# Five stages of an audio tower: GpSimd's work in the ternary network goes to VectorE, ScalarE and TensorE, and each norm's first two groups are made a stage earlier

## The chip, the cores and the metric

The kernel runs on 1 core of one Trainium2 chip. The metric is the device time of one execution in microseconds, the median of the runs of a kernel.

## The reference

Input are 16 samples. After a patch embedding there are 128 tokens of 256 channels a sample (2048 tokens), which go through four layers of an attention-like block and a feed-forward block with a residual sum each. The change touches five blocks in a row. Cut to what they compute:

```python
# L0_attn, its last part: exact gelu network
x = x + gelu(layernorm(x) @ fc1_w + fc1_b) @ fc2_w + fc2_b            # 256 -> 1024 -> 256
# L0_ffn: ternary weights
h = h + relu(norm(h) @ q(W1).T + b1) @ q(W2).T + b2
# L1_attn: gated sum
q, k, v = split(norm(h) @ Wqkv + bqkv)                                # q and k scaled to length 1
h = h + (q * sum_tokens(k * v)) @ Wout + bout
# L1_ffn: ternary weights, mean and variance over the 1024 hidden channels
u = gelu(norm(h) @ Wq(W_fc).T)
mu = mean(u); var = mean((u - mu) ** 2)
h = h + ((u - mu) * rsqrt(var + 1e-5) * ln_w + ln_b) @ Wq(W_proj).T
# L2_attn: attention with rotary positions, starts with norm(h) and q, k, v
```

`norm` is a layernorm over the 256 channels of a token, without gain and bias except in L0_attn.

## The kernel before, in words

Channels lie on the 128 partitions, in two chunks (`CC` = 2); tokens are the free dimension, in four groups (`NG` = 4) of `G` = 512. The program is a row of stages (`Stage`). In each, five engines run written-out programs, which wait for each other at semaphores; at its end all engines meet. No stage starts before all of the one in front is done. `k.h` is the residual stream, `k.x` the normed tokens.

**A norm** of one group is a job of the class `Norm` (L239). GpSimd adds the two chunks (`pair`, L254), TensorE multiplies the sum by a matrix of 1/256 for the mean (L260), VectorE subtracts (`centre`, L265), ScalarE squares (L270), TensorE sums for the variance (L277), ScalarE takes ln and exp(-x/2) (`root`, L285 and L287), VectorE multiplies (`scale`, L295). One bank of PSUM holds the mean, one the variance, so a job's mean waits for the `centre` of the job in front, its variance for that job's ln.

**Stage A and B** are `normed_mlp` (L423), A with float32 operands and gelu, B (`bitnet_ffn`, L1020) with `split=True`. Step n of 32 stands for chunk m of 8 of the hidden layer in group g; `raise_` makes it, `lower(n - 8)` multiplies a finished one by the second layer. With `split`, both operands are cut in three bf16 parts (high, middle, low) since the ternary weights are exact in bf16: `x_high`, `x_rest`, `x_middle`, `x_low` for a group of x, and `high`, `rests`, `middle`, `low` for a hidden chunk, in turn on ScalarE and VectorE. The norm of group 0 stands ahead of the loops, that of group g + 1 at m = 1 and m = 3 of group g. In the last steps VectorE also makes the ternary weights of the network after it.

**Stage C** is `gated_sum` (L1029), one time step t for a group: its norm at t, its six products at t + 1, its output product at t + 2. Its weights are loaded by a DMA that is issued when the stage starts.

**Stage D** is `absmean_ffn` (L1182). As B, with a second norm over the hidden layer inside. Chunk n is made at step n (`raise_`, L1223); after a group's eight, TensorE sums four pairs of chunks for the mean (`hidden_mean`, L1247, steps 9, 17, 25, 33), ScalarE negates it (`minus`, L1301), VectorE adds it to each chunk (`centre`, L1370), makes the high part with the gain (`high`, L1377) and the rest (L1384), ScalarE the middle part and the square (L1305, L1311), and TensorE multiplies twelve steps behind (`lower`, L1236). The pairs of chunks, the low part and the pairs of squares are GpSimd's (L1455, L1464, L1460). The variance (`hidden_var`, L1257) takes four products of paired squares at steps 20, 28 and 36 and at the end; then come ln and exp (`deviation`, L1325) and `finish` (L1416, L1420), which scales the product and adds it to `h`. Each engine's order is written by hand:

```python
for n in range(MEAN, NSTEP + VAR - HC):           # VectorE
    centre(n - MEAN)
    high(n - MEAN - 1), rests(n - MEAN - 1)
    ...
for n in range(NSTEP + MEAN + 4):                 # GpSimd
    low(n - MEAN - 2)
    pair_hidden(...)
    pair_squares(...)
```

**Stage E** is the part of `rope_attention` that `attention_front` (L1572) makes: norm of group t at time step t, products, rotation at t + 1. Two loads of weights are issued at its start, and before its products TensorE waits for both.

## Time and profile before

| what | us |
|---|---|
| median of 3 runs | 2532.06 (2531.36 to 2541.46) |
| the profiled execution's own time | 2531.57 |
| its span in the trace | 2528.7 |
| TensorE busy | 1919.6 (76%) |
| TensorE loading weights | 1056.8 (42%) |
| VectorE busy | 1440.3 (57%) |
| ScalarE busy | 1224.8 (48%) |
| GpSimd busy | 692.8 (27%) |

The shares are means over many stages with different limits, and the table tells little on the five of this change, which cover 271 to about 900 us. To read them one cuts the span at the changes of stage, and takes busy time and waits from each piece. TensorE's granted clock over the whole span was 0.865 of full speed.

### The profile page before, as it was taken

Reading aid. Unit: us, or ns where it says so; the run is one execution under the profiler, and the core shown is the slowest. Engines: PE = TensorE matmul, PEld = TensorE weight load, DVE = VectorE, ACT = ScalarE, POOL = GpSimd, SP = SyncE. Lnnn points to the kernel's source line nnn. Section 1 sums busy time; section 2 is a strip of 40 time slices with the busy share of each in tenths; the row PEclk is TensorE's granted clock in tenths of the full one; section 3 lists DMA queues with packets and bytes.
Section 4 is the critical chain, followed back from the end, with each engine's and each line's share of the span. In section 5 each row is a group of like instructions: output and inputs, shape, how many; then the busy total and the mean of one; then the engine's idle time right before and its main releaser. Section 6 shows DMA issues by size and latency. Waiting matters only on the chain. (4 is left out here: it accounts for less than half of the span.)

```text
span 2528.7 us, 27020 instructions
## 1 busy us (share of the span) xinstructions
PE 1919.6 (76%) x8000; PEld 1056.8 (42%) x8042; DVE 1440.3 (57%) x2326; ACT 1224.8 (48%) x2901; POOL 692.8 (27%) x528
## 2 busy tenths in 40 slices
PE   5694796987786889879934999543559998995487
PEld 3253342433332445335432666321425555554165
DVE  4346324643587378459740111378758888887434
ACT  3563323743553378329611122145557877785223
POOL 1010000011365332233223111100029887870000
PEclk8897898998898989999956999756659999996797
DMA  2000000000001200000022332200023020100201
GB/s 97 0 0 0 33 0 34 1 17 0 1 0 47 121 1 2 0 1 1 1 92 72 109 124 81 101 1 0 1 44 72 24 65 30 38 1 1 86 1 33
DMA packets 23499, 84.25 MB, mean 33 GB/s; under 512 B 3927, under 2 KB 7512, under 8 KB 18920
## 3 DMA queue, kind: packets, MB, share of 16 engines
q1 hardware_dynamic: 19448, 70.41, 8.3%
q0 software_dynamic: 3072, 8.46, 0.9%
q10 hardware_dynamic: 866, 3.95, 0.4%
q8 instruction: 62, 1.02, 0.2%
q14 instruction: 51, 0.42, 0.1%
HBM read 63.58 MB, written 19.22 MB: 33 GB/s over the span
## 5 line engine op out<-in xcount | busy, mean ns | idle before, releaser
L2710 PE MATMUL banks<-dbl,consts 128*128 128x512 f32 x512 | 244.6, 601 | 2.1 <-ACT a L2761 1.2
L2810 DVE TENSOR_TENSOR_SCAN hid<-banks,hid 128x1024 f32<-128x1024 f32 x86 | 196.5, 2285 | 22.1 <-ACT banks L2744 14.3
L2754 ACT ACTIVATE dbl<-banks,dbn 128x256 f32<-128x256 f32 x384 | 154.7, 477 | 86.9 <-PE banks L2701 86.9
L1930 ACT ACTIVATE hid<-banks,neg 128x128 f32<-128x128 f32 x512 | 180.8, 399 | 26.2 <-DVE neg L1954 25.4
L2701 PE MATMUL banks<-consts,hid 128*128 128x128 f32 x688 | 101.4, 284 | 41.0 <-DVE hid L2810 23.7
L2240 ACT ACTIVATE hid<-banks,vecs 128x512 f32<-128x512 f32 x64 | 44.0, 687 | 178.0 <-PE banks L2210 178.0
L1930 ACT ACTIVATION_READ_ACCUMULATOR hid<-banks,neg 128x1 f32 x512 | 121.8, 239 | 0.0
L2701 PEld LDWEIGHTS banks<-consts,hid 128*128 128x128 f32 x688 | 81.8, 144 | 95.4 <-DVE hid L2810 51.9
L2710 PEld LDWEIGHTS banks<-dbl,consts 128*128 128x128 f32 x512 | 89.0, 194 | 66.9 <-issue 63.2
L2210 PE MATMUL banks<-a,w 128*128 128x512 f32 x256 | 112.7, 599 | 1.3 <-DVE a L2250 1.3
L2220 PE MATMUL banks<-w,hid 128*128 128x256 f32 x512 | 112.6, 381 | 0.8 <-ACT hid L2240 0.8
L254 POOL TENSOR_TENSOR x<-h 128x512 f32<-128x512 f32 x20 | 25.0, 1264 | 291.4 <-POOLq L64 259.4
L2220 PEld LDWEIGHTS banks<-w,hid 128*128 128x128 f32 x512 | 96.6, 190 | 15.4 <-ACT hid L2240 1.6
L2810 DVE TENSOR_TENSOR_SCAN weights<-banks,weights 128x1024 f32<-128x1024 f32 x42 | 96.0, 2285 | 9.2 <-ACT banks L2744 9.2
L2795 POOL TENSOR_TENSOR hid<-inv,x 128x1024 f32<-128x1024 f32 x42 | 98.5, 2361 | 9.6 <-PE banks L2701 8.0
L2250 DVE COPY a<-banks 128x1024 f32<-128x1024 f32 x8 | 9.8, 1224 | 145.9 <-PE banks L2199 145.9
L502 ACT ACTIVATE hid<-banks,vecs 128x512 f32<-128x512 f32 x64 | 43.7, 684 | 97.2 <-PE banks L473 61.2
L2295 POOL DMA_INDIRECT rows_back<-d,dest x32 | 30.7, 958 | 215.6 <-DVE d L2279 210.7
L1954 DVE TENSOR_REDUCE neg<-banks 128x8 f32<-128x1024 f32 x64 | 78.4, 1224 | 17.0 <-PE banks L1875 12.3
L2744 ACT ACTIVATE banks<-a,A 128x508 f32<-128x508 f32 x128 | 83.5, 698 | 5.3 <-DVE banks L2829 5.3
L2744 ACT ACTIVATE banks<-b,A 128x508 f32<-128x508 f32 x128 | 83.7, 699 | 0.0
L1965 DVE COPY hid<-banks 128x512 f32<-128x512 f32 x128 | 81.8, 680 | 0.5 <-PE banks L1886 0.5
(503 smaller groups left out, 4609.2 us busy)
## 6 DMA issues: line engine op xcount, KB each, us to landing
w<-in_moe SPq DMA_DIRECT2D x16, 1024.0 KB, 7.4
x<-b_rows SPq DMA_DIRECT2D x32, 256.0 KB, 3.1
c<-rows_in SPq DMA_DIRECT2D x8, 520.0 KB, 9.0
weights<-in_L_ffn SPq DMA_DIRECT2D x1, 4104.0 KB, 13.4
b<-in_L_ffn SPq DMA_DIRECT2D x2, 2048.0 KB, 8.3
rows_in<-c SPq DMA_DIRECT2D x2, 2048.0 KB, 9.8
rows_back<-c SPq DMA_DIRECT2D x2, 2048.0 KB, 18.4
scale<-b_rows SPq DMA_DIRECT2D x16, 256.0 KB, 3.3
```

Source lines behind the costliest of these rows:

```text
L1930: ins = nc.scalar.activation(e[:, c, h * N:(h + 1) * N], src[:, h], ACT.Exp, bias=neg[:, c, h:h + 1], accum_out=tot[:, c, h:h + 1])
L1954: nc.vector.tensor_reduce(neg[:, c], score_banks(c), AX.X, ALU.max, negate=True).then_inc(s["max_ready"], 1)
L1965: nc.vector.tensor_copy(pt[:, c, j * G:(j + 1) * G], ps[4 + j]).then_inc(s["p_copied"], 1)
L2210: mm = nc.tensor.matmul(ps[2 + m % 4], w1[e % 2][:, c, m * P:(m + 1) * P], xT[e % 2][:, c], start=c == 0, stop=c == CC - 1)
L2220: mm = nc.tensor.matmul(dst, hid[:, m, q * P:(q + 1) * P], w2[e % 2][:, m], start=m == 0, stop=m == HC - 1)
L2240: nc.scalar.activation(hid[:, m], ps[2 + m % 4], ACT.Gelu, bias=bias).then_inc(s["hidden_ready"], 1)
L2701: mm = nc.tensor.transpose(hT[a][:, o:o + P], H[i % NH][:, c, at:at + N], k.const("ident"))
L2710: mm = nc.tensor.matmul(yT[a], k.const("ident"), zT[i % 2][:, 2 * a:2 * a + 2].rearrange("p b m -> p (b m)"), start=n == 0, stop=n == ST - 1)
L2744: ins = nc.scalar.activation(t(dA[i % 2][:, c]), t(groups(delta[ch], g)), ACT.Exp, scale=A[:, ch * ST + n:ch * ST + n + 1])
L2754: ins = nc.scalar.activation(zT[i % 2][:, b], hT[u][:, t * C:(t + 1) * C], ACT.Copy, scale=dbn[:, g * BG + b, ST + n:ST + n + 1])
L2795: v.tensor_tensor(H[i % NH], dx[q % NP], wide(b_wide[n]), ALU.mult).then_inc(s["input_ready"], 1)
L2810: v.tensor_tensor_scan(fold(h), fold(dA[i % 2]), fold(h), 0.0, ALU.mult, ALU.add).then_inc(s["scanned"], 1)
```

## The change

Every stage after A is entered with the normed tokens of groups 0 and 1 already in `x` (`DONE = 2`). The stage in front makes them, as two more norm jobs (their index in `x` is `(g + 1) % NG`), once its own `finish` has written these groups of `h`: GpSimd waits for that and makes the pair, the other engines do the rest at the steps of the following group. A, which is entered as before, has six norm jobs, B, C and D have four (two of their own and two for the next stage), E has two. In D, besides:

- `high` goes from VectorE to ScalarE, the gain as the activation's scale.
- `low` and `pair_hidden` go from GpSimd to VectorE.
- `pair_squares` is gone: `hidden_var` multiplies all eight squares, eight products where four were.
- GpSimd has only the four pairs of the norm jobs.

```diff
 # normed_mlp, TensorE (A and B)
-                    if m == 0:
-                        pe.wait_ge(s["x_low"] if split else s["normed"], g + 1 if split else per * (g + 1))
+                    if m == 0 and split:
+                        pe.wait_ge(s["x_low"], g + 1)
+                    if m == 0 and not split and g >= DONE:
+                        pe.wait_ge(s["normed"], per * (g - DONE + 1))
...
-                norm.mean(pe, 0, at(x, 0)), norm.var(pe, 0)
+                if not DONE:
+                    norm.mean(pe, 0, at(x, 0)), norm.var(pe, 0)
                 for n in range(NSTEP + HC):
                     g, m = n // HC, n % HC
-                    if g + 1 < NG and m == 1:
-                        norm.mean(pe, g + 1, at(x, g + 1))
-                    if g + 1 < NG and m == 3:
-                        norm.var(pe, g + 1)
+                    if g + 1 >= DONE and m == 1:
+                        if g == NG:
+                            pe.wait_ge(s["threshold_ready"], 1)
+                        norm.mean(pe, g + 1 - DONE, at(x, (g + 1) % NG))
+                    if g + 1 >= DONE and m == 3:
+                        norm.var(pe, g + 1 - DONE)
...
                     if tern and n == NSTEP - HC + 2:
-                        pe.wait_ge(s["centred"], CC * NG)
+                        pe.wait_ge(s["centred"], CC * (NG + 1 - DONE))
 # normed_mlp, GpSimd
-                for g in range(NG):
-                    norm.pair(pool, g, at(src, g), at(x, g))
+                for g in range(DONE, NG):
+                    norm.pair(pool, g - DONE, at(src, g), at(x, g))
+                for g in range(2):
+                    pool.wait_ge(s["finished"], CC * (g + 1))
+                    norm.pair(pool, NG - DONE + g, at(k.h, g), at(x, g))
 # gated_sum, VectorE (C); the other engines in the same way
-                for t in range(NG + 2):
-                    if t < NG:
-                        norm.centre(dve, t, at(h, t), at(x, t))
+                for t in range(1, NG + 2):
+                    if t >= DONE:
+                        norm.centre(dve, t - DONE, at(h, t % NG), at(x, t % NG))
                     if t >= 2:
                         gate(t - 2)
-                    if t < NG:
-                        norm.scale(dve, t, at(x, t))
+                    if t >= DONE:
+                        norm.scale(dve, t - DONE, at(x, t % NG))
 # absmean_ffn, TensorE (D)
+                    if n in (26, 34):
+                        pe.wait_ge(s["minus_ready"], q)
+                        norm.mean(pe, NG - DONE + q - 3, at(x, q - 3))
...
-                    for i in range(4):
-                        pe.wait_ge(s["squares_paired"], 4 * g + i + 1)
-                        nc.tensor.matmul(norm.var_bank, k.const("avg"), squares[:, HC * (g % 2) + 2 * i], start=i == 0, stop=i == 3).then_inc(s["squares_used"], 1)
+                    for m in range(HC):
+                        pe.wait_ge(s["squares_ready"], HC * g + m + 1)
+                        mm = nc.tensor.matmul(norm.var_bank, k.const("avg"), squares[:, HC * (g % 2) + m], start=m == 0, stop=m == HC - 1)
+                    mm.then_inc(s["squares_used"], 1)
...
+                    if n in (30, 38):
+                        pe.wait_ge(s["var_log"], q - 1)
+                        norm.var(pe, NG - DONE + q - 3)
 # absmean_ffn, ScalarE
-                nc.scalar.preload_act_table_set("natural_log_exp_and_others")
-                norm.square(a, 0, at(x, 0)), norm.root(a, 0)
-                x_high(0)
-                norm.square(a, 1, at(x, 1))
+                x_high(0), x_high(1)
                 x_middle(0)
...
+                    if 0 <= n - MEAN - 1 < NSTEP:
+                        high(n - MEAN - 1)
 # absmean_ffn, VectorE
                 for n in range(MEAN, NSTEP + VAR - HC):
+                    if n == MEAN:
+                        pair_hidden(0, 0), pair_hidden(0, 1), pair_hidden(0, 2), pair_hidden(0, 3)
                     if 0 <= n - MEAN < NSTEP:
                         centre(n - MEAN)
                     if 0 <= n - MEAN - 1 < NSTEP:
-                        high(n - MEAN - 1), rests(n - MEAN - 1)
+                        rests(n - MEAN - 1)
+                    if 0 <= n - MEAN - 2 < NSTEP:
+                        low(n - MEAN - 2)
+                    if n % 2 == 0 and HC <= n - 2 < NSTEP:
+                        pair_hidden((n - 2) // HC, (n - 2) % HC // 2)
...
+                    if n in (27, 35):
+                        norm.centre(dve, NG - DONE + (n - 27) // HC, at(h, (n - 27) // HC), at(x, (n - 27) // HC))
+                    if n in (32, 40):
+                        norm.scale(dve, NG - DONE + (n - 32) // HC, at(x, (n - 32) // HC))
 # attention_front, TensorE (E); called with DONE=2
-                for t in range(LAG + NG):
+                for t in range(1 if DONE else 0, LAG + NG):
...
-                        pe.wait_ge(s["normed"], NORMED[max(j for j in range(len(jobs)) if jobs[j][0] == g) + 1])
+                        if g >= DONE:
+                            pe.wait_ge(s["normed"], NORMED[max(j for j in range(len(jobs)) if jobs[j][0] == g) + 1])
```

### How the order moves

TensorE at the end of stage A and the start of stage B, before (L461 is `raise_`, a product of the first layer, L473 `lower`, one of the second, L260 a norm's mean, L277 its variance, L64 and L450 the change of stage):

```order
L461 MATMUL banks<-x,weights 128x512 x2
L473 MATMUL banks<-hid,weights 128x512 x2
L461 MATMUL banks<-x,weights 128x512 x2
L473 MATMUL banks<-hid,weights 128x512 x18
L64 UNCONDITIONAL_BRANCH
L450 UNCONDITIONAL_BRANCH
L260 MATMUL banks<-x,consts 128x512
L277 MATMUL banks<-sq,consts 128x512 x2
L461 MATMUL banks<-a,c 128x512 x6
L260 MATMUL banks<-x,consts 128x512
L461 MATMUL banks<-a,c 128x512 x12
```

and after (L463 and L475 are the same products):

```order
L475 MATMUL banks<-hid,weights 128x512 x2
L463 MATMUL banks<-x,weights 128x512 x2
L475 MATMUL banks<-hid,weights 128x512 x4
L260 MATMUL banks<-x,consts 128x512
L475 MATMUL banks<-hid,weights 128x512 x4
L277 MATMUL banks<-sq,consts 128x512 x2
L475 MATMUL banks<-hid,weights 128x512 x10
L64 UNCONDITIONAL_BRANCH
L450 UNCONDITIONAL_BRANCH
L463 MATMUL banks<-a,c 128x512 x54
```

The mean and variance of stage B's first group have moved up across the change of stage, between the last products of A (those of group 1 are shown, those of group 0 stand further up), and B begins with the products of nine chunks.

VectorE in the second hidden group of stage D, before (L1370 centres a chunk, L1377 makes the high part, L1384 the rest):

```order
L1370 TENSOR_TENSOR a<-a,minus 128x512
L1377 TENSOR_SCALAR b<-a,vecs 128x512
L1384 SCALAR_TENSOR_TENSOR rest<-a,vecs,b 128x512
L1370 TENSOR_TENSOR a<-a,minus 128x512
L1377 TENSOR_SCALAR b<-a,vecs 128x512
L1384 SCALAR_TENSOR_TENSOR rest<-a,vecs,b 128x512
L1388 TENSOR_TENSOR x<-x,d 128x2x512
L1370 TENSOR_TENSOR a<-a,minus 128x512
L1377 TENSOR_SCALAR b<-a,vecs 128x512
```

and after (L1403 centres, L1410 makes the rest, L1414 the low part, L1420 a pair sum, L1424 is `x_rest`):

```order
L1403 TENSOR_TENSOR a<-a,minus 128x512
L1410 SCALAR_TENSOR_TENSOR rest<-a,vecs,b 128x512
L1414 TENSOR_TENSOR c<-rest,b 128x512
L1420 TENSOR_TENSOR pairs<-hid 128x512
L1403 TENSOR_TENSOR a<-a,minus 128x512
L1410 SCALAR_TENSOR_TENSOR rest<-a,vecs,b 128x512
L1414 TENSOR_TENSOR c<-rest,b 128x512
L1424 TENSOR_TENSOR x<-x,d 128x2x512
L1403 TENSOR_TENSOR a<-a,minus 128x512
L1410 SCALAR_TENSOR_TENSOR rest<-a,vecs,b 128x512
L1414 TENSOR_TENSOR c<-rest,b 128x512
```

The high part has gone to ScalarE; low part and pair sum have come from GpSimd.

ScalarE at the start of stage D, before (L1317 is `x_high`, L1321 `x_middle`, L1297 `hidden`, L270, L285 and L287 a norm):

```order
L1290 UNCONDITIONAL_BRANCH
L1330 ACT_TABLE_LOAD
L270 ACTIVATE sq<-x 128x512 x2
L285 ACTIVATE scale<-banks,consts 128x512
L287 ACTIVATE scale<-scale 128x512
L1317 ACTIVATE d<-x 128x1024
L270 ACTIVATE sq<-x 128x512 x2
L1321 ACTIVATE d<-x 128x1024
L1297 ACT_TABLE_LOAD
L1297 ACTIVATE hid<-banks 128x512
L284 ACT_TABLE_LOAD
L285 ACTIVATE scale<-banks,consts 128x512
L287 ACTIVATE scale<-scale 128x512
```

and after (L1350 is `x_high`, L1354 `x_middle`, L1322 `hidden`):

```order
L1315 UNCONDITIONAL_BRANCH
L1350 ACTIVATE d<-x 128x1024 x2
L1354 ACTIVATE d<-x 128x1024
L1322 ACT_TABLE_LOAD
L1322 ACTIVATE hid<-banks 128x512
L1354 ACTIVATE d<-x 128x1024
L270 ACTIVATE sq<-x 128x512 x2
L1322 ACTIVATE hid<-banks 128x512 x3
L270 ACTIVATE sq<-x 128x512 x2
L1322 ACTIVATE hid<-banks 128x512
L284 ACT_TABLE_LOAD
L285 ACTIVATE scale<-banks,consts 128x512
```

The stage no longer begins with a table load and a norm, but with the split of the first two groups.

## Rows read from the trace of the kernel before

**Rows 1.** Busy us per window: length, PE, PEld, DVE, ACT, POOL, clock, DMA, GB/s

```profile
400.40:520.50 120.10, 99.11 (x401) 42.91 (x410) 77.05 (x104) 72.72 (x122) 4.92 (x4) 0.92 0.05 18
520.50:618.00 97.50, 84.23 (x184) 36.04 (x184) 35.08 (x40) 45.04 (x65) 13.07 (x12) 0.93 0.03 11
618.00:813.30 195.30, 141.84 (x478) 56.29 (x488) 134.25 (x142) 93.61 (x144) 98.89 (x68) 0.89 0.00 0
```

**Rows 2.** Timeline, start of B: start us, us, engine, line, what, idle before

```profile
400.39 4.93 POOL L254 TENSOR_TENSOR x<-h 128x512 f32<-128x512 f32 x4 [134.32 <-POOLq L64]
...
411.75 1.06 ACT L518 ACTIVATE a<-x 128x1024 bf16<-128x1024 f32 x1 [1.36 <-DVE x L295]
...
416.86 2.34 PE L461 MATMUL banks<-a,c 128*128 128x512 bf16 x5 [7.86 <-DVE a L566]
...
438.28 0.69 ACT L502 ACTIVATE hid<-banks,vecs 128x512 f32<-128x512 f32 x1
...
439.47 0.59 PE L473 MATMUL banks<-d,c 128*128 128x512 bf16 x2
...
439.89 0.69 ACT L502 ACTIVATE hid<-banks,vecs 128x512 f32<-128x512 f32 x1
```

**Rows 3.** Timeline of TensorE, end of A

```profile
381.58 15.61 PE L473 MATMUL banks<-hid,weights 128*128 128x512 f32 x36
```

**Rows 4.** DMA issues at the start of C, us to landing; timeline there

```profile
weights<-in_L_attn SPq DMA_DIRECT2D x1, 1024.0 KB, 5.0
...
531.61 7.11 PE L1063 MATMUL banks<-x,weights 128*128 128x512 f32 x16 [1.48 <-DVE x L295]
```

**Rows 5.** Timeline of TensorE in D: first product, a norm's variance, hidden means

```profile
635.15 2.34 PE L1223 MATMUL banks<-d,tern 128*128 128x512 bf16 x5 [8.72 <-DVE d L1392]
...
659.28 3.68 PE L277 MATMUL banks<-sq,consts 128*128 128x512 f32 x4 [2.91 <-ACT scale L285]
...
667.62 3.60 PE L1247 MATMUL banks<-pairs,consts 128*128 128x512 f32 x8
...
694.79 2.74 PE L1247 MATMUL banks<-pairs,consts 128*128 128x512 f32 x6
...
728.69 2.74 PE L1247 MATMUL banks<-pairs,consts 128*128 128x512 f32 x6
...
766.06 2.74 PE L1247 MATMUL banks<-pairs,consts 128*128 128x512 f32 x6
```

**Rows 6.** D: sources (ns min/median/max), a wait (us, times, longest), a timeline row

```profile
L1370 DVE TENSOR_TENSOR hid<-hid,minus x16: 677/692/1759, 671.9 to 764.8; 128x512 f32<-128x512 f32 x16
...
L1377 DVE TENSOR_SCALAR b<-hid,vecs x16: 473/928/1496, 673.1 to 771.4; 128x512 bf16<-128x512 f32 x16
...
L1384 DVE SCALAR_TENSOR_TENSOR rest<-hid,vecs,b x16: 750/1524/1674, 673.6 to 772.8; 128x512 f32<-128x512 f32 x16
...
L1305 ACT ACTIVATE b<-rest x32: 614/628/636, 675.8 to 799.2; 128x512 bf16<-128x512 f32 x32
...
PE banks L1236 <- POOL c L1464: 24.2, 18, 4.0
...
653.61 2.75 PE L1223 MATMUL banks<-d,tern 128*128 128x512 bf16 x12
```

**Rows 7.** E: the second load's landing, then TensorE's timeline

```profile
weights<-in_L_ffn SPq DMA_DIRECT2D x1, 1032.0 KB, 7.1
...
825.51 7.13 PE L1643 MATMUL banks<-x,weights 128*128 128x512 f32 x16 [1.61 <-DVE x L295]
...
846.10 7.53 PE L1643 MATMUL banks<-x,weights 128*128 128x512 f32 x16
...
866.18 7.03 PE L1643 MATMUL banks<-x,weights 128*128 128x512 f32 x16
...
881.65 7.03 PE L1643 MATMUL banks<-x,weights 128*128 128x512 f32 x16
```

195 lines of the change are left out of this document (97 added, 98 removed).

## The prediction

> **What bounds the kernel now.** I read the busy time by stage first. Stage A is the 1024-wide network of `mlla` (271 to 400.4 us), stage B the ternary network `bitnet_ffn`, stage C `gated_sum`, stage D the ternary network with mean and variance (`absmean_ffn`), stage E the attention front of layer 2 from 813.3 on. [rows 1] give B, C and D: 120.1, 97.5 and 195.3 us. In C TensorE is busy 86% of the time. In D it is not: 141.8 of 195.3 us, with VectorE at 134.3 and GpSimd at 98.9. So D is the stage in which another engine than TensorE sets the pace.
>
> Then I read the hand-over from A to B in the timeline. The stage starts at 400.4; its first product comes at 416.4 to 416.9 [rows 2]. These 16 us are one chain: pair, mean, centre, square, variance, root, scale, and then the split of x in three bf16 parts, which itself goes from 411.75 to 416.4, 4.7 us. Nothing else can run. The same gap lies at the start of D: 618.1 to 635.15, 17 us [rows 5]. At the start of C it is 11 us (520.5 to 531.6) [rows 4], in E 12 us (813.3 to 825.5) [rows 7].
>
> Last the inside of D. The means of the hidden groups start at 667.6, 694.8, 728.7 and 766.1 [rows 5], so a group takes 27, 34 and 37 us, and 47 us remain from the last one to the end at 813.3. TensorE waits 24.2 us in the stretch for `low`, which GpSimd makes [rows 6]. The two VectorE operations beside it that read two tiles of SBUF swing between 0.68 and 1.76 us (`centre`) and between 0.75 and 1.67 us (`rests`), and `high` between 0.47 and 1.50 us [rows 6]: they are short when GpSimd is idle.
>
> **A, plus 5.2 us.** It makes its own four norms and now two more: on TensorE two passes for the mean and four for the variance each. 36 f32 passes take 15.61 us without a gap, 0.43 us each [rows 3], so 12 passes cost 5.2 us. TensorE has no slack from here to the end of A, so all of it is paid. The two table loads of ScalarE in the first added job fall where TensorE was not kept waiting by the same job before: nothing. The new wait of the thresholds' product for one more `centre` has four products between it and that mean: nothing.
>
> **B, minus 8.7 us.** Without the norm in front, the split starts when ScalarE has loaded its table, at 401.7, and the first product at 406.5, against 416.4. Then comes the filling up to the first product of the second layer, which was at 439.47 [rows 2]. Eight steps follow ScalarE, whose undisturbed step is 438.28 to 439.89, 1.61 us [rows 2]: hidden(0) at about 409.4 (first products at half clock), seven steps 11.3, x_high and x_middle together 2.1, x_low and the next product 1.2: 424.0, or 15.4 us earlier. Four norms now lie in the stretch that TensorE fills, where two lay: 12 passes, 5.2 us. In the last one VectorE is late by the thresholding, about two steps behind; I take 1.5 us of waiting, bounds 0 and 3 (one step of VectorE work and two products). Minus 15.4, plus 6.7.
>
> **C, minus 1.5 us.** The norm is gone, but the weights are sent for only when the stage starts, and land 5.0 us later [rows 4], at 525.5. The products of t=1 start there and not at 531.6: 6.1. TensorE has then been idle, and a cold start costs: at the start of B five bf16 passes took 2.34 us [rows 2], where twelve take 2.75 in a warm stretch [rows 6]. I take 2 us, and get back one norm's variance (1.7): minus 5.8. At t=4 a norm is added to full TensorE work, plus 2.6. At t=5 the added `centre` stands ahead of the gate on VectorE, and waits for a mean that comes behind the output product: 0.86, two hand-overs and 0.6 of the work, plus 1.7; the rest of that norm lies in a hole.
>
> **D, minus 28.6 us.** *Front.* x_high comes first, so the split takes 4.7 us, and I add 0.9 for x_rest, which meets the two pairs that GpSimd still makes there. First product at S+5.6 instead of S+17.0. From it to the end of the first hidden mean (667.62 plus 3.43) it was 35.9 us [rows 5]. Now two norms lie in it, not three variances and two means; TensorE's work is 9 steps of six bf16 passes (12 passes are 2.75 [rows 6]) 11.6, two norms 5.2, the mean 3.4, and the wait for the root (2.91 before [rows 5]) stays once, about 5 with the pairs that VectorE now makes ahead of the mean; cold start 2. That is 27.2; the chains walked engine by engine give 28.8, and I take that: the mean ends at S+34.4, not S+53.0. Minus 18.6.
>
> *Steady part.* Per step VectorE had centre, high and rests; now centre 0.68, rests 0.75, low 0.68 and half a pair 0.34, 2.45 us at the undisturbed durations [rows 6], with x, norm and finish work about 3.1. ScalarE gets `high` at the 0.63 us of its other copies [rows 6]. TensorE gets 16 more f32 products for the variance, 32 passes, 13.8 us in the whole stage. These come as blocks of 16 passes, 6.9 us, in which ScalarE cannot take the next hidden chunk. VectorE has about a step of work left and then stands, 5.3 us; at a mean it stands 3.3. By group, from mean end to mean end: first 8x2.45 plus 3.3, 22.8 (was 27.2); second 19.6 plus 3.3, plus 5.3 for the variance, plus x and finish work 4.8, 33 (was 33.9); third the same plus 4 for a norm whose variance waits for the deviation behind a table load, 37 (was 37.4). From the end of the last mean to the end of the stage it was 43; now three steps and a variance 11.7, then steps up to low(31) at 25, then 1.3, a variance block of 6.9 where 3.4 stood, and 5.8 for root, finish and end: 39. Sum 132 against 142: minus 10.
>
> The two pairs at S take GpSimd half of the 4.93 us that four take [rows 2], to S+2.5, and x_rest is ready at S+1.15; 0.9 us is what the slow forms of the two-tile operations lose [rows 6]. The Trainium skill ("SBUF — State Buffer", "Who interferes with whom") says that a VectorE instruction with two SBUF inputs and a GpSimd instruction that reads SBUF lock each other out for the whole instruction. The swings of `centre` and `rests` agree with it; by that rule alone x_rest would lose 1.3 us and not 0.9, and the sum would be minus 40.3.
>
> **E, minus 7.1 us.** The second load of weights lands 7.1 us after 813.7 [rows 7], at 820.8; products start at 821.0 and not at 825.5, less 2 for the cold clock: minus 2.5. One time step less carries a norm: a step with one takes 846.1 to 866.2, 20.1 us, one without 866.2 to 881.65, 15.5 [rows 7]. Minus 4.6.
>
> **Sum.** Plus 5.2, minus 8.7, minus 1.5, minus 28.6, minus 7.1 is minus 40.7 on the profiled execution's 2531.57 us: 2491 us. The median of the runs is 2532.06, half a microsecond more.
>
> **Rivals.**
> *More is gained in D (0.12).* The standing after each block is made up and TensorE alone bounds: 20.2, 31.0 and 32.2 us of passes for the three groups and 36 to the end, 119.5 instead of 132: 2478 us. For it: B's filled stretch runs almost at TensorE's rate. Against it: in D every `low` hangs on four hand-overs between two engines.
> *The steady part gains nothing (0.14).* ScalarE becomes as full as VectorE was, and the two wait for each other in turn. ScalarE had 93.6 us of work in D [rows 1] and gets 32 copies of 0.63, 20 us, where VectorE did them in 0.47 at best. Then only the fronts pay, 2501 us. The Trainium skill ("Perfetto Trace Analysis", "Optimizing Scalar/DVE Operations") speaks against the move of `high` in the same sense: where VectorE has a fast mode for an operation, it is the faster engine for it.
> *Slower (0.03).* One mechanism: ScalarE and VectorE, each in strict order, lose their overlap altogether, so that a step costs the whole chain centre, high, rests, middle, low, 3.4 us and five hand-overs, with the blocks and finish on top some 5.2 us where it is 4.1 now (142 us over 35 steps). It decides from 4.9 us a step on, where the steady part loses the 31 us that the rest gains; at 5.2 it gives 2541 us. Against it: the programs are staggered by a step, `centre` of the next chunk stands ahead of `rests` on VectorE.
> *The change does not do what it says at C and E (0.06).* If the weights came later than shown (another 5 us each), the fronts of C and E would gain nothing: 2501 us.
>
> **How the numbers follow.** The forecast has 0.65. I take as no change what is within 0.5% (12.7 us), about what a measurement of this kernel can tell. Faster by more than that holds for the forecast and all rivals but the slow one, save for mixtures: 0.93. Within: 0.04. Slower: 0.03. The range: D from minus 45 to minus 12, B between minus 11 and minus 5, C between minus 4 and plus 2, E between 0 and minus 10; not all at one end together: 2470 to 2512.
>
> **What would show it.** In the profile after: first product of B about 6 us after the stage's start, then TensorE full; B some 111 us long, C 96, D 167, E's part up to the end of its last product 7 us shorter. `centre` and `rests` of D at 0.7 us throughout; the wait of TensorE for `low` gone from GpSimd, and smaller at VectorE; waits of ScalarE for TensorE at each variance block. A longer than before by over 7 us, hidden means of D spaced more than 38 us, or `high` on ScalarE over 0.7 us would make me wrong.

## The result and the profile after

| | before | changed |
|---|---|---|
| median of the runs | 2536.28 us (2531.14 to 2543.7, 6 runs) | 2516.18 us (2506.74 to 2517.42, 6 runs) |
| profiled execution, its time | 2531.57 us | 2516.18 us |
| its span | 2528.7 us | 2514.4 us |

The ratio is 0.9913, with an interval of 0.9888 to 0.9938: the change gains about 22 us (16 to 28), where 41 were forecast, and the time lies above the range (2470 to 2512).

Busy time by stage in the changed kernel; the columns are those of [rows 1]. The lines are stage B, C, D, and E up to its last products:

```profile
408.30:519.90 111.60, 96.94 (x401) 42.29 (x410) 78.38 (x104) 72.69 (x122) 5.03 (x4) 0.95 0.05 20
519.90:617.20 97.30, 83.61 (x184) 36.26 (x184) 35.93 (x40) 44.95 (x66) 13.94 (x13) 0.93 0.03 11
617.20:798.70 181.50, 143.94 (x509) 61.02 (x520) 103.41 (x158) 110.58 (x175) 6.74 (x4) 0.94 0.00 1
798.70:874.50 75.80, 59.79 (x159) 31.31 (x160) 24.91 (x33) 20.43 (x39) 22.18 (x46) 0.89 0.34 140
```

TensorE at the fronts of B, C and E, and inside D its first product, the hidden means and the variance blocks:

```profile
414.73 11.87 PE L463 MATMUL banks<-a,c 128*128 128x512 bf16 x41 [9.60 <-DVE a L574]
...
525.33 12.43 PE L1078 MATMUL banks<-x,weights 128*128 128x512 f32 x24 [7.18 <-DMA weights<-in_L_attn]
...
622.33 2.34 PE L1241 MATMUL banks<-d,tern 128*128 128x512 bf16 x5 [6.25 <-DVE d L1428]
...
644.61 3.60 PE L1267 MATMUL banks<-pairs,consts 128*128 128x512 f32 x8
...
669.49 3.60 PE L1267 MATMUL banks<-pairs,consts 128*128 128x512 f32 x8
...
680.96 7.03 PE L1279 MATMUL banks<-squares,consts 128*128 128x512 f32 x16
...
752.59 4.50 PE L1267 MATMUL banks<-pairs,consts 128*128 128x512 f32 x8
...
786.02 7.03 PE L1279 MATMUL banks<-squares,consts 128*128 128x512 f32 x16
...
808.73 8.95 PE L1664 MATMUL banks<-x,weights 128*128 128x512 f32 x16 [15.68 <-DMA weights<-in_L_ffn]
```

Beside [rows 1] this reads: B 8.5 us shorter, C 0.2, D 13.8 (by the stages' first and last instructions C is 0.3 and D 13.7). A is 5.1 longer and E, to the first product of its last group, 2.1 shorter; the unchanged code ahead of A and behind E came out 2.8 and 2.4 us longer in this execution, which makes the 14.3 us between the spans. The front of D is shorter than was forecast: the first hidden mean ends at 648.2, 31.0 us behind the stage's start (S+53.0 before [rows 5]). But from there to the end of the stage it is 150.5 us, where it was 142. GpSimd's work in D has fallen from 98.9 to 6.7 us and VectorE's from 134 to 103, and yet TensorE stands still for 37.6 of 181.5 us.

What the operations on one chunk cost now (ns, least, median, most; L1403 is `centre`, L1414 `low`, L1410 `rests`, L1333 `high`), beside [rows 6]:

```profile
L1403 DVE TENSOR_TENSOR a<-a,minus x16: 677/684/693, 673.8 to 778.9; 128x512 f32<-128x512 f32 x16
...
L1414 DVE TENSOR_TENSOR c<-rest,b x32: 677/684/693, 654.8 to 783.5; 128x512 bf16<-128x512 f32 x32
...
L1410 DVE SCALAR_TENSOR_TENSOR rest<-hid,vecs,b x16: 741/750/1497, 652.1 to 758.4; 128x512 f32<-128x512 f32 x16
...
L1333 ACT ACTIVATE b<-hid,vecs x16: 704/712/722, 651.3 to 757.6; 128x512 bf16<-128x512 f32 x16
```

And the waits from 650 to 798 us (in total, times, longest):

```profile
DVE rest L1410 <- ACT b L1333: 36.7, 16, 7.6
...
PE banks L1254 <- DVE c L1414: 19.8, 12, 4.5
ACT a L1322 <- PE banks L1241: 16.6, 12, 7.5
```

The operations are as fast as forecast; the wait for `low` has moved from GpSimd (24.2 us [rows 6]) to VectorE (19.8), and behind it stands a new one: VectorE waits 36.7 us for `high`. The timeline shows how. ScalarE (L1322 is `hidden`, L1333 `high`, L1337 `middle`, L1343 `square`), then VectorE:

```profile
680.58 0.71 ACT L1333 ACTIVATE b<-a,vecs 128x512 bf16<-128x512 f32 x1
681.19 0.62 ACT L1337 ACTIVATE b<-rest 128x512 bf16<-128x512 f32 x1
681.71 0.62 ACT L1343 ACTIVATE squares<-a 128x512 f32<-128x512 f32 x1
689.33 0.60 ACT L1322 ACTIVATE hid<-banks 128x512 f32<-128x512 f32 x1 [6.99 <-PE banks L1241]
689.82 0.71 ACT L1333 ACTIVATE b<-a,vecs 128x512 bf16<-128x512 f32 x1
...
683.73 0.68 DVE L1403 TENSOR_TENSOR a<-a,minus 128x512 f32<-128x512 f32 x1
690.56 0.75 DVE L1410 SCALAR_TENSOR_TENSOR rest<-a,vecs,b 128x512 f32<-128x512 f32 x1 [6.15 <-ACT b L1333]
```

`centre` of this chunk ends at 684.4. Its `high` could run then; it runs at 689.82, because ScalarE's order has `hidden` of a chunk ten places newer in front, and TensorE makes that product only behind the block at 680.96.

### The profile page after: what moved, and what is told of

Its sections match the earlier page's. It is cut to its first block and busy times, and to the rows that moved or that the text cites. A ratio compares the mean times of both kernels' runs of the same rounds, so it can differ in the third digit from the quotient of the medians.

```text
span 2514.4 us, 27065 instructions
## 1 busy us (share of the span) xinstructions
PE 1921.9 (76%) x8031; PEld 1063.0 (42%) x8074; DVE 1411.7 (56%) x2342; ACT 1245.5 (50%) x2935; POOL 602.6 (24%) x464
## 3 DMA queue, kind: packets, MB, share of 16 engines
q8 instruction: 63, 1.03, 0.2%
## 5 line engine op out<-in xcount | busy, mean ns | idle before, releaser
L2834 DVE TENSOR_TENSOR_SCAN hid<-banks,hid 128x1024 f32<-128x1024 f32 x86 | 196.5, 2285 | 22.1 <-ACT banks L2768 14.5
L1954 ACT ACTIVATION_READ_ACCUMULATOR hid<-banks,neg 128x1 f32 x512 | 138.7, 279 | 0.0
L2244 PEld LDWEIGHTS banks<-w,hid 128*128 128x128 f32 x512 | 96.6, 190 | 15.4 <-ACT hid L2264 1.6
```

The lines of the kernel that those rows point to most:

```text
L1954: ins = nc.scalar.activation(e[:, c, h * N:(h + 1) * N], src[:, h], ACT.Exp, bias=neg[:, c, h:h + 1], accum_out=tot[:, c, h:h + 1])
L2244: mm = nc.tensor.matmul(dst, hid[:, m, q * P:(q + 1) * P], w2[e % 2][:, m], start=m == 0, stop=m == HC - 1)
L2834: v.tensor_tensor_scan(fold(h), fold(dA[i % 2]), fold(h), 0.0, ALU.mult, ALU.add).then_inc(s["scanned"], 1)
```

## The experiments

Two measures keep the stages apart. **D** is the time from the first product of `absmean_ffn` to the end of the last write of `h`: 177.9 us before, 176.1 after. **E** is from there to the first product of E's last group: 68.6 and 66.5. They are needed, since code that is the same in all versions is not equally long in all profiled executions: from E's last group to the kernel's end it took 1640.3 to 1653.0 us. Three executions with D as in the changed kernel gave 176.1, 176.5 and 173.1, so differences of D under 4 us count for little. E varies more: ten executions with E as in the changed kernel gave 63.4 to 70.6 us, and two with E as before 68.6 and 70.5, so the 2.1 us between 68.6 and 66.5 lie within its spread.

### Order on ScalarE, or the variance block, or the load

**High back on VectorE.**

```diff
 # absmean_ffn, ScalarE
-                    if 0 <= n - MEAN - 1 < NSTEP:
-                        high(n - MEAN - 1)
 # VectorE; high as tensor_scalar
-                        rests(n - MEAN - 1)
+                        high(n - MEAN - 1), rests(n - MEAN - 1)
```

> One edit inside absmean_ffn of the changed kernel: high goes back from ScalarE to VectorE, as tensor_scalar ahead of rests. Everything else of the change stays. Theory T1 (in the changed kernel high stands on ScalarE behind hidden of a newer chunk and behind the two table loads of deviation, so that rests, low and with them the lower products on TensorE come late): the waits of rests on high, 36.7 us in sum, go, the stretch from the end of the first hidden means to the end of the stage falls from 150.6 us to 138 to 143, absmean_ffn from 181.5 to 169 to 174, the time by about 8 to 12 us. Theory T2 (the eight products of each hidden variance instead of four hold TensorE, about 3.3 us more a group, 13 in all; VectorE has room for high either way): the stretch stays within 2 us of 150.6, and only the name of the wait of rests changes. Theory T3 (VectorE becomes full once high is back: 32 x 0.43 us = 14 us more on 103 of 181): the stretch is the same or up to 3 us longer.

2514.75 us, ratio 0.9912 (0.9886 to 0.9939); D 174.6. `rests` no longer waits for `high`, but `low` now waits for `middle` (19.0 us), which also stands behind `hidden`, and TensorE waits 20.7 us for `low`. As T1 put it, with `high` the culprit, it is wrong; the 36.7 us were a name for something that stays when `high` goes. The result is the one that T2 (eight variance products instead of four) and T3 (VectorE full again) expected, so this run does not decide between them and the order on ScalarE; the next ones do.

**Older chunks first.** The same instructions; only their place in a step of ScalarE differs (they also come ahead of a norm's squares and table loads, where a step has them).

```diff
                 for n in range(NSTEP + MEAN + 2):
                     q, r = n // HC, n % HC
+                    if 0 <= n - MEAN - 1 < NSTEP:
+                        high(n - MEAN - 1)
+                    if 0 <= n - MEAN - 2 < NSTEP:
+                        middle(n - MEAN - 2), square(n - MEAN - 2)
                     if q >= 1 and r == MEAN - HC and q - 1 < NG:
                         negative_mean(q - 1)
                     if n < NSTEP:
                         hidden(n)
...
-                    if 0 <= n - MEAN - 1 < NSTEP:
-                        high(n - MEAN - 1)
-                    if 0 <= n - MEAN - 2 < NSTEP:
-                        middle(n - MEAN - 2), square(n - MEAN - 2)
```

> Same instructions as the changed kernel; only their order on ScalarE inside absmean_ffn differs: in each step high, middle and square of the older chunks stand ahead of negative_mean and hidden of the newest one. T1 (strict order on ScalarE: high waits behind a hidden whose product TensorE gives late, since TensorE itself waits for lower): most of the 36.7 us of waits of rests on high goes, the stretch from the first means to the end falls from 150.6 to 140 to 145 us, the kernel is 6 to 10 us shorter than the changed one. If it is the amount of work on ScalarE and the table loads that count, not the order: hidden gets late instead, TensorE waits for its banks, and the stretch stays at 148 to 153. T2 (the variance products): stays at 149 to 152.

2498.27 us, ratio 0.9856 (0.9832 to 0.988); D 160.9, 15.2 less. From the first mean to the last write of `h` it takes 135.0 us, better than the 140 to 145 that T1 expected of it; the means' spacings were 24.9, 40.4 and 43.6 and are 22.2, 35.2 and 36.2. The stage in one line, and its waits:

```profile
616.40:782.50 166.10, 139.38 (x509) 60.23 (x520) 102.94 (x158) 110.78 (x175) 6.71 (x4) 0.97 0.00 1
```

```profile
DVE rest L1410 <- ACT b L1333: 25.1, 10, 7.5
...
PE banks L1254 <- DVE c L1414: 9.9, 9, 3.0
```

Of the 15.4 us by which this window is shorter than that of D in the changed kernel, 10.8 are idle time of TensorE (26.7 for 37.6) and 4.6 busy time: the same 509 passes at a granted clock of 0.97 for 0.94.

**Four variance products.**

```diff
-                    for m in range(HC):
-                        pe.wait_ge(s["squares_ready"], HC * g + m + 1)
-                        mm = nc.tensor.matmul(norm.var_bank, k.const("avg"), squares[:, HC * (g % 2) + m], start=m == 0, stop=m == HC - 1)
+                    for i in range(4):
+                        pe.wait_ge(s["squares_paired"], 4 * g + i + 1)
+                        mm = nc.tensor.matmul(norm.var_bank, k.const("avg"), squares[:, HC * (g % 2) + 2 * i], start=i == 0, stop=i == 3)
 # GpSimd: pair_squares again; the norm's pairs at steps 24 and 32
```

> The changed kernel with the squares of absmean_ffn paired on GpSimd again, so that each hidden variance is four products instead of eight; high, low and the pairs of hidden stay where the change put them. T2 (the doubled variance block is what lengthens each group): each block falls from 7.0 to about 3.7 us, the stretch behind the first means from 150.6 to 138 to 142 us, the kernel is 9 to 12 us shorter. T1 (order on ScalarE): the block shortens but the wait for high or lower takes its place; the stretch falls by 0 to 4 us. Rival on the other side: GpSimd at about 1.4 us a pair holds up VectorE through their common port and the pair comes late, so the wait of the variance grows: the stretch is 0 to 4 us longer.

2505.0 us, ratio 0.9884 (0.986 to 0.9907); D 172.4. Each block is 3.60 us as expected, but three of them lie ahead of the last, 10.3 us, and D is 3.7 shorter at most. TensorE waits 23.4 us for `low`, 3.6 more. The kernel's time fell by more than D's, but its profiled execution is also the one with the shortest unchanged rest (1640.3). This run alone does not rule T2 out, because GpSimd's pairs cost VectorE time: 15 of its operations on chunks took 1.75 to 1.77 us beside them, some 15 us over their medians in all, where in the changed kernel two were slow. The run before it does: with all eight products in place the order alone gave 15.2 us. T2 is not the main cause.

**The division of work as before, hand-over kept.** `high` as in the first experiment, four products as in the third, and

```diff
 # from VectorE to GpSimd
-                    if 0 <= n - MEAN - 2 < NSTEP:
-                        low(n - MEAN - 2)
-                    if n % 2 == 0 and HC <= n - 2 < NSTEP:
-                        pair_hidden((n - 2) // HC, (n - 2) % HC // 2)
+                    if 0 <= j < NSTEP:
+                        low(j)
+                    if n % 2 == 0 and 0 <= n - 2 < NSTEP:
+                        pair_hidden((n - 2) // HC, (n - 2) % HC // 2)
```

> The changed kernel, but the inner work of absmean_ffn divided among the engines as before the change (high on VectorE, low and both kinds of pairs on GpSimd, four variance products), while the two groups that the stage in front hands over stay. This separates the hand-over from the redistribution. If the two add up: the front (start of the stage to the end of the first hidden means) is longer than the changed kernel's 30.9 us by what GpSimd's pairs cost, about 33 to 36 us, and the stretch behind it is the 142.3 us of the kernel before, so the stage is 175 to 178 us and the kernel 3 to 6 us shorter than the changed one. If GpSimd's pairs of the norm, now among low and the pairs, get in the way: 180 us or more, and then the redistribution was worth something for the hand-over.

2512.43 us, ratio 0.9911 (0.9888 to 0.9934); D 174.8, and the first mean ends 25.9 us behind the first product, as in the changed kernel (25.9). The ratio is the changed kernel's (0.9913) as far as can be told. So the hand-over gives all of the change's gain (most of it ahead of the first product, where D does not reach), and the new division of work, the larger part of the diff, gives nothing that can be told from noise.

**Variance products spread, two a step,** alone and with the order turned round:

```diff
-                    if q >= 2 and r == VAR - 2 * HC and q - 2 < NG:
-                        hidden_var(q - 2)
+                    if q >= 2 and 1 <= r <= 4 and q - 2 < NG:
+                        hidden_var(q - 2, r - 1)
```

> The changed kernel with one edit on TensorE: the eight products of a group's hidden variance are spread, two in each of four steps, instead of standing in one block of 7.0 us; the order on ScalarE is the changed kernel's. Measured so far from the first product of absmean_ffn to the last write of h: changed kernel 176.1 us, high back on VectorE 174.6, four products instead of eight 172.4, older chunks first on ScalarE 160.9. Theory O (what costs is that ScalarE reaches high and middle of older chunks only after hidden of a newer one, whose product TensorE has not made yet, so each hold-up of TensorE is handed round the ring of engines): without the block the hold-up of up to 7.5 us of hidden goes, but hidden still stands first; 170 to 174 us. Theory B (the block itself, because deviation and its two table loads come after it): the log can be taken as early as before, so nothing is gained, 175 to 178.

> Both edits: older chunks first on ScalarE, and the hidden variance spread two products a step. The order alone gave 160.9 us from the first product to the last write of h. Theory O: the block of 7.0 us no longer holds up anything once the order is right, since lower has its input ready; TensorE does the same work, so 158 to 162 us. If bunching still costs with the order right: 154 to 158.

Alone: 2509.45 us, ratio 0.9903 (0.9887 to 0.992), D 175.1. The hold-up of `hidden` falls from 7.5 to 3.6 us at most, but `rests` still waits 36.6 us for `high`, in 17 pieces, the longest 7.0 us for 7.6. With the order: 2496.16 us, ratio 0.9846 (0.9826 to 0.9865), D 158.2. So theory O is too hopeful about the spreading alone; the bunching costs nothing by itself that shows, and some 3 us once the order is right, within the spread.

**Older first, and squares in pairs.** Both edits as above.

> Older chunks first on ScalarE, and the squares paired on GpSimd so that each hidden variance is four products. If TensorE's own work is now what bounds the stretch, each of the three blocks inside it and the one at its end are 3.4 us shorter: 160.9 minus 10 to 14 gives 147 to 151 us, the kernel some 10 us below the 2498 of the order alone. If GpSimd's pairs come late or hold up VectorE: 155 to 162 us, no gain over the order alone.

2494.69 us, ratio 0.9844 (0.9828 to 0.986), D 159.1. The expectation of 147 to 151 is missed: TensorE has less to do and waits more for `low` (15.1 us for 9.9). A reason stands in VectorE's rows: beside GpSimd's pairs nine `rests`, three `pair_hidden`, two `centre` and one `low` took 1.3 to 1.8 us, some 14 us over their medians in all, where with older chunks first alone two `rests` did (2 us). For `low` the longest is 1.76 us, where in the changed kernel none is over 0.69. How much of that reached TensorE was not measured apart.

### Is the new division worth anything?

The division as before with `middle` and `square` first; then `high` on VectorE but `low` and the pairs kept there too; then the kernel before with that order alone:

> The inner work of absmean_ffn divided among the engines as before the change (high on VectorE, low and both pairs on GpSimd, four variance products), the hand-over of two groups kept, and middle and square of older chunks put ahead of hidden on ScalarE. The same division without the new order gave 174.8 us from the first product to the last write of h; the changed division with the new order gave 160.9. If the order alone is what was missing, whatever engine does the rest: 158 to 163 us, and the change's move of work off GpSimd is worth nothing even then. If the move off GpSimd pays once the order is right (GpSimd's low at about 1.5 us a chunk stays in the chain of a chunk): 166 to 174 us.

> The changed kernel with high back on VectorE and, on ScalarE, middle and square of older chunks ahead of hidden. With the order but high on ScalarE: 160.9 us from the first product to the last write of h; with the order and the whole old division: 171.4. If it is taking low and the pairs off GpSimd that pays (about 1.5 us a chunk in the chain low to TensorE): 159 to 163. If it is high on ScalarE that pays: 168 to 172.

> The kernel before with one edit: in absmean_ffn middle and square of older chunks stand ahead of hidden on ScalarE. The kernel before takes 177.9 us from the first product to the last write of h. If the order was costing it time as well, as it did in the changed kernel (15.2 us): 163 to 170 us and a kernel 8 to 15 us shorter. If there the chunk's chain over GpSimd's low is what ends last, the order gives 0 to 5 us, as between the two versions with the old division and the hand-over (174.8 and 171.4): 173 to 178.

The first took 2511.14 us (ratio 0.9914, 0.9894 to 0.9934), the second 2503.58 (0.9872, 0.9846 to 0.9898), the third 2534.87 (0.9998, 0.9986 to 1.001; its D 173.3, for 177.9). D of the versions with the hand-over, us:

| division of work | `hidden` first | older chunks first |
|---|---|---|
| as before | 174.8 | 171.4 |
| `low` and pairs off GpSimd, eight products | 174.6 | 166.2 |
| and `high` to ScalarE | 176.1 | 160.9 |

The left column is flat, the right one falls by 10.5. Of that the work taken off GpSimd has 5.2 and `high` on ScalarE 5.3, each from one pair of executions and little over the spread of 4 us; neither expectation for the second kernel (159 to 163, 168 to 172) held. The whole times tell only the first row from the last (0.9914 and 0.9856, intervals apart). The kernel before did not lose by the order as the changed one did: in the old division turning it round gives 3 to 5 us of D, about the spread, and nothing that the whole time shows. That GpSimd's `low` in the chain is the reason is argued, not shown.

### The five microseconds missing in E

```diff
 # attention_front, SyncE: a semaphore of its own for the second load
-                    sp.dma_start(to[:], come).then_inc(s["weights_in"], 16)
+                    sp.dma_start(to[:], come).then_inc(s["others_in" if n else "weights_in"], 16)
 # TensorE
-                        pe.wait_ge(s["weights_in"], 16 * len(coming))
+                        pe.wait_ge(s["weights_in"], 16)
 # GpSimd
+                if DONE:
+                    for j in range(len(jobs)):
+                        pair(j)
                 for t in range(1 if DONE else 0, LAG + NG + 1):
...
-                    for j in steps[t]:
+                    for j in steps[t] if not DONE else []:
                         pair(j)
```

> The changed kernel with two edits in attention_front of layer 2, where 5 us of the prediction are missing: TensorE waits for the first of the two weight loads alone (it landed 6.2 us after its issue, the second 9.6), and GpSimd makes the norm's pairs ahead of all cosines instead of behind the four of the step. Theory for the missing 5 us (the second load lands late, and the pair of the third group stands behind four cosines): from the last write of h to the first product 10.3 falls to 6.5 to 7 us, the wait of the mean product for GpSimd of 2.99 us goes, the stage is 4 to 7 us shorter. Rival (the loads share the DMA engines, so the first lands no sooner than it did and something else, the zeroing or the table load, holds the stage): 0 to 2 us.

> The changed kernel, where in attention_front of layer 2 TensorE waits for the first of the two weight loads alone; GpSimd's pairs stay where the change has them. With both edits the stage was 11.7 us shorter from the last write of h to the first product of the last group. If the two edits add up: this one gives 4 us of it (first product 6 us behind the last write of h instead of 10.3), and the wait for the pair stays or grows, since TensorE comes to it sooner and GpSimd's four cosines still stand before it. If the pair was hidden by nothing else, the stage is 3 to 4.5 us shorter; if the wait takes it back, 0 to 2.

Both edits: 2503.28 us, ratio 0.9873 (0.985 to 0.9896), E 54.9, 11.7 us less than in the changed kernel and more than the 4 to 7 expected. The semaphore alone: 2507.05 us, ratio 0.99 (0.987 to 0.993), E 63.0; the first product comes 6.6 us behind the last write of `h` for 10.3, as expected, and the wait for the pair stays at 2.99. But in the ten executions without this edit the first product came 7.5 to 10.3 us behind that write, and E took 63.4 us at the least, so what the semaphore is worth by itself, 1 to 4 us, is hardly told from the spread; the 54.9 us of both edits lie far outside it. The landings in the changed kernel:

```profile
weights<-in_L_ffn SPq DMA_DIRECT2D x1, 1032.0 KB, 9.6
weights<-in_L_attn SPq DMA_DIRECT2D x1, 1024.0 KB, 6.2
```

Between the two runs lie some 8 us for the pairs, more than the two waits of 3 us that they end. The first experiment of all, whose E is the changed kernel's and the longest, shows what more there can be. TensorE in its second group, then the granted clock there (the last three columns are clock, DMA share, GB/s):

```profile
824.93 2.08 PE L260 MATMUL banks<-x,consts 128*128 128x512 f32 x2 [2.99 <-POOL x L254]
826.80 9.12 PE L1662 MATMUL banks<-x,weights 128*128 128x512 f32 x16
```

```profile
820.00:825.00 5.00, 2.01 (x7) 0.68 (x5) 1.38 (x2) 0.66 (x2) 4.06 (x6) 0.92 0.31 131
825.00:830.00 5.00, 5.00 (x6) 2.12 (x7) 2.96 (x5) 1.23 (x2) 1.04 (x8) 0.50 0.00 0
830.00:835.00 5.00, 5.00 (x12) 2.14 (x11) 0.74 (x2) 1.79 (x3) 0.00 (x0) 0.90 0.00 0
```

and the same place with both edits, where no pause stands before it:

```profile
818.86 1.02 PE L260 MATMUL banks<-x,consts 128*128 128x512 f32 x2
819.72 7.03 PE L1665 MATMUL banks<-x,weights 128*128 128x512 f32 x16
```

Behind this pause of 3 us the granted clock is 0.50, the lower level of 1.2 GHz, until some 830 us, and sixteen passes take 9.12 us for 7.03. That is not the rule: behind the first pause the passes took over 9 us in two of the eleven executions that have it. With the semaphore alone, from which the 8 us are counted, they took 7.03 us behind the first pause and 7.58 behind the second. The pairs made ahead take away the pauses and with them the slow passes.

### All together

> Older chunks first on ScalarE, hidden variance spread two products a step, and both edits in attention_front. The parts measured apart: 158.2 instead of 176.1 us in absmean_ffn, 54.9 instead of 66.5 in attention_front; the sum against the changed kernel is 29.5 us. If they add up: 2484 to 2490 us. If one eats from the other: 2491 to 2498.

> Older chunks first on ScalarE, squares paired on GpSimd with four variance products, and both edits in attention_front. The parts measured apart: 159.1 instead of 176.1 us, and 54.9 instead of 66.5. If they add up: 2484 to 2490 us, within 4 us of the version with spread products. If one eats from the other (GpSimd comes from its pairs late to the blanks and pairs of attention_front): 2491 to 2498.

> Both edits in attention_front, spread products, older chunks first, and high on VectorE. The version with high on ScalarE has 158.2 us and 2483.48 us in all. If VectorE (0.45 us for high against 0.7 us on ScalarE) has room: 155 to 159 us and 2479 to 2485. If VectorE gets late, since high, rests and low then follow each other on it: 160 to 166 us, 2485 to 2492.

| | us (median) | ratio to before | D | E |
|---|---|---|---|---|
| spread products | 2483.48 | 0.9806 (0.9789 to 0.9823) | 158.2 | 55.2 |
| pairs on GpSimd | 2480.36 | 0.9799 (0.978 to 0.9818) | 159.1 | 54.5 |
| spread, `high` on VectorE | 2486.22 | 0.98 (0.9774 to 0.9825) | 160.5 | 55.9 |

They add up: by the ratios (0.9913 for the changed kernel) the first is 27 us below it, for 29.5 worked out, and the second 29. Which of the two is faster can't be told. Both are about 50 us faster than the kernel before, over twice what the change gave. The third has both D and time in its second bracket (160 to 166, 2485 to 2492), just. With `high` at 0.48 us on VectorE, against 0.71 on ScalarE, D is 2.3 us longer, which is within the spread: no gain from the shorter operation, and no loss that is shown.

## Why the prediction was wrong

- **A, plus 5.2.** 5.1 measured. Right.
- **B, minus 8.7.** 8.5 by the stage's length. First product 6.4 us in, for 6.1; first product of the second layer 24.0 us in, for 23.6. Right in its steps too.
- **C, minus 1.5.** 0.3 measured. The weights landed 5.4 us after their issue, not 5.0; the first product started 5.7 us sooner, not 6.1, and 24 passes took 12.43 us where 0.43 each makes 10.3: the cold start is 2.1, for the 2 taken. The remaining 0.8 of the miss is not traced.
- **D, front, minus 18.6.** 22.1 measured. First product at S+5.1 for S+5.6; from it to the mean's end 25.9 us, for 28.8. The lower figure of the two that stood there, 27.2, would have been nearer.
- **D, steady part, minus 10.** This is the step that failed: 8 us were lost, an error of 18. From mean end to mean end, and to the end of the stage, it took 24.9, 40.4, 43.6 and 41.6 us for 22.8, 33, 37 and 39; the prediction's own signs of being wrong (means more than 38 us apart, `high` over 0.7) both came. The prices of the operations were right (0.68, 0.75, 0.68; `high` 0.71 for 0.63), and so were the blocks (7.03 for 6.9). What was wrong is the overlap: the sum lets each group take VectorE's work and the time it stands at a block, 5.3 us, "with about a step of work left", and nothing else. Spreading the blocks over four steps gave nothing (D 175.1), the order on ScalarE 15.2 us. The prediction added up, step by step, how busy each engine is. It did not follow one chunk through ScalarE's queue.
- **E, minus 7.1.** 2.1 measured. Two terms were wrong. The second load landed after 9.6 us, not 7.1, so products began 10.0 us into the stage where 7.7 was forecast. And the 4.6 us for "one time step less carries a norm" rest on a misread row: the 15.5 us of [rows 7] are not a step without a norm. In the kernel before, TensorE makes a norm's variance in it, and what it lacks is the wait for the next group's pair and that group's mean:

```profile
865.22 1.12 PE L260 MATMUL banks<-x,consts 128*128 128x512 f32 x2 [2.99 <-POOL x L254]
...
873.05 1.88 PE L277 MATMUL banks<-hid,consts 128*128 128x512 f32 x4
```

  Two such waits of 3 us lay in E before and two lie in it now; what the step at t=1 lost is one variance, 1.7 us, and that the cold passes took back (8.95 us for 7.03, which the prediction had priced at 2). So the step took 19.8 us where 15.5 was forecast. GpSimd makes the pair behind the step's four cosines, and with the pairs ahead of them both waits went.

That D would be tight could have been seen from the order of the instructions alone. `middle` of chunk j is in ScalarE's step j+11, behind `hidden(j+11)` and `high(j+1)`. `hidden(j+11)` waits for the product of chunk j+11, and the second layer's product of chunk j comes on TensorE one step later. Between them lie six passes of chunk j-1 and six of chunk j+12: twelve, 2.75 us [rows 6]. In that time a chain must pass: `hidden` 0.60, `high` 0.71, `middle` 0.62, `low` 0.68, which is 2.61 us, and then four hand-overs between engines. (By the other way, over `rests(j+1)` at 0.75, which stands ahead of `low(j)` on VectorE, it is 2.74.) With older chunks first, `middle(j)` stands behind `hidden(j+10)`, and the chain has a whole step more.

The traces have the size of this. TensorE in a step with nothing special in it (L1241 is `raise_`, L1254 `lower`), in the changed kernel and then with older chunks first:

```profile
687.83 1.46 PE L1241 MATMUL banks<-d,tern 128*128 128x512 bf16 x6
...
690.42 1.46 PE L1241 MATMUL banks<-d,tern 128*128 128x512 bf16 x6
691.98 0.60 PE L1254 MATMUL banks<-b,tern 128*128 128x512 bf16 x2
```

```profile
684.03 1.46 PE L1241 MATMUL banks<-d,tern 128*128 128x512 bf16 x6
...
687.91 0.59 PE L1254 MATMUL banks<-b,tern 128*128 128x512 bf16 x2
```

Each first line is the product of chunk 20, each last line the first passes of the second layer for chunk 9. From the end of the one (689.29 and 685.49) to the start of the other it is 2.69 us in the changed kernel, and 2.42 us with older chunks first, where TensorE does not wait. So in an undisturbed step the chain costs about 0.3 us, and that is the small part. Counted from the first product of the stage, chunk 31's product comes 9.8 us sooner with older chunks first, and four steps have 8.5 of that: 2.7 at the very first product of the second layer, behind the first hidden mean, and 2.5, 1.6 and 1.7 at chunks 24, 25 and 30, behind `deviation`. There ScalarE has been held by ln, exp and two table loads, and the order decides whether it then serves what TensorE waits for. TensorE's two waits behind the first `deviation`, in the changed kernel and with older chunks first:

```profile
701.28 0.61 PE L1254 MATMUL banks<-b,tern 128*128 128x512 bf16 x2 [3.46 <-DVE c L1414]
...
707.27 1.03 PE L1254 MATMUL banks<-b,tern 128*128 128x512 bf16 x2 [3.23 <-DVE c L1414]
```

```profile
693.91 0.61 PE L1254 MATMUL banks<-b,tern 128*128 128x512 bf16 x2 [0.66 <-DVE c L1414]
...
699.91 0.61 PE L1254 MATMUL banks<-b,tern 128*128 128x512 bf16 x2 [2.97 <-DVE c L1414]
```

In the changed kernel the second table load (1.28 us) and `hidden` come ahead of `high` and `middle`; with older chunks first they come behind them. Behind its second wait the changed kernel's TensorE also ran at a granted clock of 0.50 (707.0 to 709.8 us), the lower level of 1.2 GHz, so that two passes took 1.03 us for 0.61; with older chunks first the clock stayed at 1.00 there. The other 5.4 of the 15.2 us lie between chunk 31's product and the last hidden mean.

That the order is the cause is shown by its being worth 15.2 us with all else equal; where the time lies is read from one execution of each. Why the left column of the table is flat is argued only. With `high` on VectorE the chain on ScalarE is 0.71 us shorter, so the 2.61 us cannot be the reason there; but VectorE's own step is then 0.68, 0.48, 0.75, 0.68 and half a pair, 2.93 us, longer than TensorE's 2.59 (687.83 to 690.42), and turning the order round gave 8.4 us there too. In the old division `low` on GpSimd is in the chain, at 1.15 us at the least and 1.33 in the median.

The Trainium skill ("PSUM — Partial Sum Buffer", "Engine vs sequencer instructions") says that the queues of ScalarE, VectorE and GpSimd are strictly first in, first out. The timeline above agrees, with `high` 5.4 us behind its input.

With that order D came to 160.9 us, and the forecast for the same stretch was 161 (S+5.6 to 195.2 minus 28.6). So the sum was one for a schedule that the kernel did not have, and that the two agree so closely is partly luck: the front from the first product took 25.9 us for 28.8, the rest 135.0 for 132.

Of the rivals, "the steady part gains nothing" had the mechanism nearly (ScalarE and VectorE waiting in turn), but as a matter of ScalarE's load. Its load was 110.6 of 181.5 us, and with the load unchanged the time came back. Its price of 0 for the steady part was 8 us short as well. The fear about the weights at C and E came true in part (0.4 and 2.5 us later). The rule on operations with a fast form on VectorE ("Perfetto Trace Analysis" of the Trainium skill, "Optimizing Scalar/DVE Operations") is right on the durations, 0.48 against 0.71 us. On the time it did not decide: the version with `high` on ScalarE had the shorter D in both comparisons, by 5.3 and by 2.3 us, the second within the spread. The same section of the Trainium skill also says that with VectorE saturated it may make sense to move work to ScalarE; VectorE's step of 2.93 us above, longer than TensorE's, fits that.

## What to carry to other kernels

On an engine that works in strict order, try what serves older pieces of work ahead of what takes in new ones; otherwise any hold-up of the producer is handed round the ring. Here the new division of work bought nothing until that was done, and then 10.5 us; in the kernel before, the same turn gave nothing that the whole time shows. Before adding up busy times, take one chunk and count, between the two points where it meets the slowest engine, what stands in front of it in every queue on the way. A wait that names a moved operation need not be about it: move the operation back and look whether the wait only changes its name.

## What the hardware showed that was not expected

In E the same TensorE code with the same pauses of 2.99 us ran at two paces. In one execution (the semaphore edit alone) the clock stayed at 1.00 behind the pause at 817 to 820 us and the sixteen passes took 7.03 us; in the first experiment it fell to 0.50 behind the same pause and they took 9.12. The mean clock over the 76 us of E was 0.91 in the one and 0.83 in the other, and E took 63.0 and 70.6 us. What decides between the two is open. With both edits in E the variation was gone too: four executions gave 54.5 to 55.9 us.
